# Splitting the probabilities and values of nine key tiles into float32r parts on GpSimd, in an eight-core transformer block

## The chip, the cores and the metric

The kernel runs on the eight cores of one Trainium2 chip, as one program without exchange between cores. Its time is the device time of the slowest core in microseconds, here as the median of the runs of a kernel. Engines are named as in the profile: PE multiplies matrices (PEld loads its weights), DVE is the vector engine, ACT the scalar engine, POOL is GpSimd and SP issues most of the DMAs.

## The reference, cut to what matters

One adaptive-layernorm transformer block over 2048 tokens of width 1024, all in float32. Attention is causal with 32 query heads of 32 dimensions in 8 groups that share keys and values; the feed-forward weights are 4-bit codes with a scale for each block of 64.

```
mod = silu(c) @ wmod                       # six rows: sa, ca, ga, sb, cb, gb
h = layernorm(x) * (1 + ca) + sa
q, k, v = h @ Wq, h @ Wk, h @ Wv           # q and k rotated
attn = softmax(causal(q @ k.T / sqrt(32)))
x = x + ga * ((attn @ v) @ Wo)
h = layernorm(x) * (1 + cb) + sb
x = x + gb * ffn(h)                        # relu(h Wg) * (h Wu), then Wd; each with a low-rank addition
Wg, Wu, Wd = NF4[codes] * absmax
```

## The kernel before

Each core owns two tiles of 128 tokens: tile number core (the low one) and tile 15 - core (the high one). It first computes keys and values of all 16 tiles (eight blocks of two), stores rotated keys and queries to scratch in a high and a low float32r part, then does attention for its own 256 tokens, then the feed-forward layer for them.

**Attention** goes group by group over the 8 key/value groups, each in 17 steps (STEPS): one step "low" (the own low tile), "high" 0, seven steps "var" (tiles that count for one of the two query tiles, by core) and "high" 1 to 8 (tiles that only the high query tile sees). PE's order is written out: at step s it does the scores of the step (float32r, keys carry a row with the maximum), in steps 0 to 8 also one score block of the next group for its row maxima (score_block), then the values of the step LAG before. ACT takes the exponential of each step's scores into one of four buffers pt, and in between applies lines of the decoder. DVE reduces the score blocks (row_max), one decoder operation behind each, then in order: copy_max, the division of the group before (divide), and the dot products of the late modulation tiles (dot_mods).

The value product of a step is a float32 matmul of pt (128 keys x 512 = 4 heads x 128 queries). A low or high tile has 64 weight columns (32 of values, 32 of ones for the sum of probabilities), a var tile 128 (both query tiles). GpSimd copies a group's values into v_fix and v_var (copy_values), one group ahead.

**Decoding.** Each weight tile of the feed-forward layer is a unit of 128x1024 codes (66 of them: gate, up, down for 22 tiles). A unit takes six Prelu lines on ACT and three operations on DVE (decode: clamp, combine, multiply by the scales). The first 33 units (STASHED = 11 tiles) are decoded ahead of the feed-forward stage and stored to a stash in device memory: six during the blocks, 24 in attention (three a group), three behind it; the other 33 are decoded during the feed-forward steps. ACT runs LEAD = 2 units ahead of DVE. SP loads a unit's codes into one of four buffers once the unit four before is decoded.

**Order around it.** GpSimd's queue also issues the loads of the late modulation tiles and of the eight tiles of Wo (two in each of the groups 4 to 7, near the beginning of the group). The output projection (L1321) waits for all eight tiles, and for its last k for the last division.

## Time and profile before

| what | value |
|---|---|
| median of 2 runs | 808.74 us (807.02 to 810.45) |
| profiled execution | 816.23 us, span of its slowest core (1) 814.1 us |
| spans of the cores | 790.2 to 814.1 us |
| busy, core 1 | PE 758.7, DVE 517.6, ACT 571.3, POOL 41.8 us |
| instructions | PE 2750, DVE 820, ACT 690, POOL 80 |
| moved by DMA | 153.58 MB, 189 GB/s |

A busy time is the union of an engine's instructions. Lines (L1280) are those of the kernel before. An arrow in brackets behind a row gives how long the engine stood idle before the instruction and what released it. The granted clock of PE is a share of full speed.

### The profile page before, as it was taken

The page shows a single profiled execution, that of the slowest core. Times are in us where ns is not written, and L with a number is a line of the kernel's source. Part 1 is how long each engine was busy: PE and PEld are TensorE (multiplying, and loading weights), DVE is VectorE, ACT ScalarE, POOL GpSimd, SP SyncE. Part 2 cuts the span into 40 slices and gives each one's busy share as a digit, 9 for nine tenths or more (in the row PEclk, how much of TensorE's full clock was granted, in tenths as well). Part 3 has the DMA queues.
Part 4 walks back from the last instruction along what each step waited for, and adds up shares of the span by engine and source line. Part 5 has one row for each costly group of instructions (what it writes and reads, how often), then busy time and mean ns, then how long its engine had stood idle before and what let it go on. Part 6 is the DMA issues. An engine that isn't in the chain of part 4 may idle for free.

```text
span 814.1 us, 8184 instructions; the slowest of 8 cores (790.2 to 814.1 us)
## 1 busy us (share of the span) xinstructions
PE 758.7 (93%) x2750; PEld 480.6 (59%) x2750; DVE 517.6 (64%) x820; ACT 571.3 (70%) x690; POOL 41.8 (5%) x80
## 2 busy tenths in 40 slices
PE   0679999999889999999999999599999999999997
PEld 0467888888654544544534434477676766667653
DVE  6688788565456999989999656544462646544002
ACT  1126767647059899899899789599999999993000
POOL 0001100002000110120220100000000000000000
PEclk9999889888579999999999998799898898989998
DMA  8897788539456968879969746726875746452001
GB/s 271 285 316 222 246 256 258 167 98 218 123 131 179 244 162 271 246 171 303 227 189 302 241 143 221 231 75 187 228 215 161 222 166 186 110 145 76 1 1 52
DMA packets 68970, 153.58 MB, mean 189 GB/s; under 512 B 8256, under 2 KB 37024, under 8 KB 67904
## 3 DMA queue, kind: packets, MB, share of 16 engines
q1 hardware_dynamic: 60576, 123.25, 51.8%
q0 software_dynamic: 6864, 24.53, 9.9%
q10 hardware_dynamic: 1488, 5.28, 2.0%
q8 instruction: 22, 0.36, 0.2%
q14 instruction: 20, 0.16, 0.1%
HBM read 126.52 MB, written 26.48 MB: 188 GB/s over the span
## 4 chain that ended last, share of the span: by engine, by line
PE 83%; DVE 7%; DMA 6%; ACT 2%; issue 1%; DVEq 0%; ACTq 0%
PE ps L1359 20%; PE ps L1280 14%; PE ps L1373 11%; PE ps L1182 7%; PE ps L1168 7%; PE ps L1258 4%; PE ps L1229 4%; PE ps L1261 3%; PE ps L1321 3%; PE ps L1363 3%; DMA wm_sb<-wmod_d 3%; DMA qs_sb<-mrow_sb 2%; PE ps L1223 2%; PE ps L1121 2%; ACT dec_sb L649 1%; PE ps L1134 1%
## 5 line engine op out<-in xcount | busy, mean ns | idle before, releaser
L649 ACT ACTIVATE dec_sb<-dec_sb,cuts_sb 128x1024 f32<-128x1024 f32 (+1 forms) x330 | 371.9, 1135 | 5.6
L1359 PE MATMUL ps<-h_sb,gu_ring_sb 128*128 128x256 f32 (+1 forms) x704 | 165.4, 396 | 0.0
L1359 PEld LDWEIGHTS ps<-h_sb,gu_ring_sb 128*128 128x128 f32 (+1 forms) x704 | 135.8, 196 | 22.8 <-issue 1.9
L765 ACT ACTIVATE pt_sb<-ps 128x512 f32<-128x512 f32 x136 | 81.3, 599 | 35.2 <-PE ps L1258 27.1
L1373 PE MATMUL ps<-d_ring_sb,x_sb 128*128 128x512 f32 (+1 forms) x176 | 90.5, 641 | 0.0
L1280 PE MATMUL ps<-pt_sb,v_fix_sb 128*64 128x512 f32 x160 | 86.2, 623 | 0.0
L1094 DVE SCALAR_TENSOR_TENSOR x_sb<-relu_sb,ps 128x256 f32<-128x256 f32 (+1 forms) x22 | 9.2, 420 | 119.4 <-ACT relu_sb L808 108.9
L832 DVE SCALAR_TENSOR_TENSOR dec_sb<-cod_sb,dec_sb 128x1024 f32<-128x1024 f32 (+1 forms) x66 | 80.5, 1220 | 1.6
L829 DVE TENSOR_SCALAR cod_sb<-cod_sb 128x1024 f32<-128x1024 int32 (+1 forms) x66 | 44.8, 679 | 46.8 <-ACT dec_sb L649 46.8
L649 ACT ACTIVATE dec_sb<-cod_sb,cuts_sb 128x1024 f32<-128x1024 int32 (+1 forms) x66 | 74.1, 1127 | 0.0
L870 DVE CUSTOM_DVE_ANT_0 wm_sb<-wm_sb,silu_c_sb 128x1024 f32<-128x1024 f32 x48 | 57.5, 1221 | 8.7 <-DMA wm_sb<-wmod_d 8.3
L1168 PE MATMUL ps<-h_sb,wkv_sb 128*128 128x256 f32 x224 | 59.7, 409 | 0.0
L1182 PE MATMUL ps<-wkv_sb,h_sb 128*128 128x256 f32 x224 | 59.2, 414 | 0.0
L1280 PE MATMUL ps<-pt_sb,v_var_sb 128*128 128x512 f32 x112 | 57.6, 595 | 0.0
L1373 PEld LDWEIGHTS ps<-d_ring_sb,x_sb 128*128 128x128 f32 (+1 forms) x176 | 31.1, 197 | 40.2 <-issue 39.2
L981 DVE TENSOR_REDUCE cand_sb<-ps 128x1 f32<-128x1024 f32 x32 | 39.0, 1218 | 23.9 <-PE ps L1223 23.9
L672 ACT ACTIVATE h_sb<-ps,mod_c_sb 128x256 f32<-128x256 f32 x56 | 31.4, 563 | 29.9 <-PE ps L1121 29.8
L1258 PE MATMUL ps<-qs_sb,ks_sb 97*128 97x512 f32 x112 | 51.4, 540 | 0.0
L1182 PEld LDWEIGHTS ps<-wkv_sb,h_sb 128*128 128x128 f32 x224 | 45.3, 210 | 6.4
L1261 PE MATMUL ps<-qs_sb,ks_sb 97*128 97x512 f32 x80 | 45.4, 567 | 3.7 <-DMA qs_sb<-mrow_sb 3.7
L1261 PEld LDWEIGHTS ps<-qs_sb,ks_sb 97*128 97x128 f32 x80 | 15.2, 190 | 54.7 <-issue 36.1
L1168 PEld LDWEIGHTS ps<-h_sb,wkv_sb 128*128 128x128 f32 x224 | 44.0, 207 | 5.5
(138 smaller groups left out, 885.6 us busy)
## 6 DMA issues: line engine op xcount, KB each, us to landing
stash<-dec_sb SPq DMA_DIRECT2D x33, 512.0 KB, 5.9
wm_sb<-wmod_d POOLq DMA_DIRECT2D x32, 512.0 KB, 8.1
scl_sb<-dscale_d SPq DMA_DIRECT2D x44, 256.0 KB
gu_ring_sb<-stash SPq DMA_DIRECT2D x22, 512.0 KB, 6.9
cod_sb<-gcodes_d SPq DMA_DIRECT2D x21, 512.0 KB, 6.5
cod_sb<-ucodes_d SPq DMA_DIRECT2D x21, 512.0 KB, 5.7
cod_sb<-dcodes_d SPq DMA_DIRECT2D x21, 512.0 KB, 7.5
wm_sb<-wmod_d SPq DMA_DIRECT2D x16, 512.0 KB, 7.0
```

The lines of the kernel that those rows point to most:

```text
L649: ins = act.activation(dec[b][0:rows, 0:cols], source[0:rows, 0:cols], ACT.Prelu, scale=scale, bias=cuts[0:rows, i:i + 1], alpha=alpha)
L765: act.activation(pt[at % PT_RING][:], st_ps[at % 2], ACT.Exp, scale=SCALE).then_inc(p_ready, 1)
L829: dve.tensor_scalar(clamped, code, LEAST, MOST, ALU.max, ALU.min).then_inc(clamp_done, 1)
L832: STT(chained, clamped, CHAIN_ZERO, chained, ALU.add, ALU.subtract).then_inc(t_done, 1)
L870: dve.tensor_tensor_reduce(w[:], w[:], silu_c[:], 1.0, 0.0, ALU.mult, ALU.add, mod_c[:, m, t:t + 1]).then_inc(mod_done, 1)
L1168: last = pe.matmul(kq_ps[use][:, part * OWN:(part + 1) * OWN], wkv[:, k, part * P:(part + 1) * P], h_of[b][:, k, :], start=(k == 0), stop= ...
L1182: last = pe.matmul(v_ps[b][:, t * DKV:(t + 1) * DKV], h_of[b][:, k, t * P:(t + 1) * P], wkv[:, k, DKV:2 * DKV], start=(k == 0), stop=(k == ...
L1258: last = pe.matmul(st_ps[at % 2], ks[b][:, first:first + P], q[t], start=(t == 0), stop=(t == 1))
L1261: last = pe.matmul(st_ps[at % 2], ks[b][:, j * P:(j + 1) * P], q[kind == "high"], start=True, stop=not diagonal)
L1280: pe.matmul(to, w, pt[at % PT_RING][:], start=(s < 2), stop=(s == NS - 1), skip_group_check=True).then_inc(p_used, 1)
L1359: last = pe.matmul(out, w[:, k * n:(k + 1) * n], h2[:, k, :], start=(k == 0 and u == G), stop=False, skip_group_check=True)
L1373: return pe.matmul(y_ps[t][:, half, :], x3[i % 3][0:n, t * P:(t + 1) * P], d_ring[i % D_RING][0:n, half * HALF:(half + 1) * HALF], start=( ...
```

## The change

It alters how the value products of the nine "high" tiles of a group are made, and who prepares them:

- GpSimd copies each probability tile pt into a float32r tile p_high and subtracts it from pt into p_low (split_p), once per high tile; the two operations and the value copies are chained by a semaphore. It does the same with the values: v_fix now has 128 columns: zeros, the high part of the values, the low part, and a block whose column 1 is one.
- PE does two float32r matmuls (p_high, p_low) against v_fix in place of one float32 matmul; all four products of the parts are added. The own low tile has its own 128-column weights own_v, the var tiles have theirs rearranged, so that every value product now writes 128 rows. LAG is 3, was 2. The value product of a high tile waits for GpSimd's p_split and no longer for the exponential alone.
- The division adds the two halves of the high tile's result (a copy and an addition, 32x512) and takes the sums from other rows.
- STASHED is 10: 30 units are stashed and 36 decoded in the feed-forward steps. Two units move between the blocks and attention; attention decodes 19 (2, 2, 3, 2, 2, 3, 2, 3 a group). SP loads units 10 and 11 ahead of the keys of group 2.
- GpSimd's queue: a group's splits and value copies come in step order, the modulation loads at step 7, and the tiles of Wo behind all splits of a group: (0, 1) after group 4, 2 after group 5, (3, 4, 5) after group 6, (6, 7) after group 7. Some buffers lie at other addresses.

```diff
--- before.py
+++ after.py
@@ -109,14 +109,15 @@
 
 
 G, U, DN = range(3)
-STASHED = 11
+STASHED = 10
 DIRECT = NF - STASHED
 UNITS = 3 * NF
 STASH_UNITS = 3 * STASHED
 UNITS_IN_BLOCK = (0, 0) + (1,) * (NBLK - 2)
-UNITS_IN_GROUP = (3,) * NKV
+UNITS_BETWEEN = 2
+UNITS_IN_GROUP = (2, 2, 3, 2, 2, 3, 2, 3)
 UNITS_BEFORE_X1 = (1, 2)
-assert sum(UNITS_IN_BLOCK) + sum(UNITS_IN_GROUP) <= STASH_UNITS
+assert sum(UNITS_IN_BLOCK) + UNITS_BETWEEN + sum(UNITS_IN_GROUP) <= STASH_UNITS
 
 
 def feed_order():
@@ -162,10 +163,12 @@
 MAX_AT = {s: j for j, s in enumerate(range(9))}
 TURN_AT = 10
 GATES_AT = 12
-LAG = 2
+V_COPIED_AT, LOADS_AT = 4, 7
+WO_AFTER_GROUP = ((0, 1), (2,), (3, 4, 5), (6, 7))
+LAG = 3
 QK = 3 * HD
 ROWS = QK + 1
-PT_RING = 4
+PT_RING, HIGH_RING = 4, 3
 GROUP_BUFS, V_BUFS = 3, 2
 WM_RING, WQ_RING = 4, 4
 XN_RING, RAW_RING = 3, 3
...
@@ -356,8 +363,9 @@
 
             return sum(2 if kind == "q" else 6 if b else 4 for i, (kind, b) in enumerate(KQ_USES[:use]) if i % 2 == use % 2)
 
+        splits = [(g, s) for g in range(NKV) for s, (kind, _) in enumerate(STEPS) if kind == "high"]
         units_of_block = np.cumsum((0,) + UNITS_IN_BLOCK).tolist()
-        units_of_group = (units_of_block[-1] + np.cumsum((0,) + UNITS_IN_GROUP)).tolist()
+        units_of_group = (units_of_block[-1] + UNITS_BETWEEN + np.cumsum((0,) + UNITS_IN_GROUP)).tolist()
         units_before_x1 = (units_of_group[-1] + np.cumsum((0,) + UNITS_BEFORE_X1)).tolist()
         step_of = {f: i for i, f in enumerate(FEED)}
         units_of_step = [units_before_x1[-1]]
@@ -498,6 +506,9 @@
                     if g == 0:
 
                         sp.wait_ge(row_in[0], DMA)
+                        for n in range(sent, units_of_group[0] + UNIT_BUFS):
+                            load_unit(n)
+                            sent = n + 1
                     if g + 2 < NKV:
                         if g % 2 == 0:
                             use = EARLY_USES + g // 2
@@ -564,6 +575,8 @@
 
             @block.gpsimd
             def _(pool):
+                chain = Chain(pool, pool_step)
+
                 def load_mod(i):
 
                     m, t = MOD_TILES[i]
@@ -592,11 +605,25 @@
                     b, own = g % V_BUFS, slice(g * HD, (g + 1) * HD)
                     if g >= V_BUFS:
                         pool.wait_ge(p_used, NS * (g - V_BUFS + 1))
-                    pool.tensor_copy(v_fix[b][:, :, 0:HD], v_all[:, 0:NFIX, own])
+                    pool.tensor_copy(own_v[b][:, 0:HD], v_all[:, 0, own])
+                    high = v_fix[b][:, :, HD:2 * HD]
+                    chain.link(pool.tensor_copy(high, v_all[:, 0:NFIX, own]))
+                    pool.tensor_tensor(v_fix[b][:, :, 2 * HD:3 * HD], v_all[:, 0:NFIX, own], high.bitcast(F32), ALU.subtract)
                     for m in range(2):
                         at = NFIX + m * NVAR
-                        last = pool.tensor_copy(v_var[b][:, :, 2 * m * HD:(2 * m + 1) * HD], v_all[:, at:at + NVAR, own])
+                        last = pool.tensor_copy(v_var[b][:, :, m * HD:(m + 1) * HD], v_all[:, at:at + NVAR, own])
                     last.then_inc(v_ready, 1)
+
+                def split_p(g, s):
+
+                    at, n = g * NS + s, splits.index((g, s))
+                    p, high, low = pt[at % PT_RING], p_high[n % HIGH_RING], p_low[at % PT_RING]
+                    pool.wait_ge(p_ready, at + 1)
+                    if n >= HIGH_RING:
+                        old = splits[n - HIGH_RING]
+                        pool.wait_ge(p_used, old[0] * NS + old[1] + 1)
+                    chain.link(pool.tensor_copy(high[:], p[:]))
+                    pool.tensor_tensor(low[:], p[:], high[:].bitcast(F32), ALU.subtract).then_inc(p_split, 1)
 
                 def load_ones(b):
                     pool.dma_start(ks[b][QK:ROWS, :], kones_d).then_inc(kones_in, DMA)
@@ -613,19 +640,24 @@
                 pool.wait_ge(kq_done, len(KQ_USES))
                 load_ones(2)
                 for g in range(NKV):
-                    if V_BUFS <= g + 1 < NKV:
-                        copy_values(g + 1)
-                    else:
-                        pool.wait_ge(st_done, NS * g + 1)
-                    for i in range(late_of_group[g], late_of_group[g + 1]):
-                        load_mod(i)
-                    if g >= NKV // 2:
+                    for s in range(NS):
+                        if STEPS[s][0] == "high":
+                            split_p(g, s)
+                        if s == V_COPIED_AT and V_BUFS <= g + 1 < NKV:
+                            copy_values(g + 1)
+                        if s == LOADS_AT:
+                            pool.wait_ge(st_done, NS * g + s)
+                            for i in range(late_of_group[g], late_of_group[g + 1]):
+                                load_mod(i)
+                    if g < NKV // 2:
+                        continue
+                    if g == NKV // 2:
                         for use in (EARLY_USES + 1, EARLY_USES + 2):
                             pool.wait_ge(roped_out[use % 2], DMA * stores_before(use + 2))
-                        for k in (2 * g - NKV, 2 * g - NKV + 1):
-                            if k == KD - 4:
-                                pool.wait_ge(v_ready, NKV)
-                            pool.dma_start(wo[k], wo_d[:, k, :]).then_inc(wo_in, DMA)
+                    for k in WO_AFTER_GROUP[g - NKV // 2]:
+                        if k >= KD - 5:
+                            pool.wait_ge(v_ready, NKV)
+                        pool.dma_start(wo[k], wo_d[:, k, :]).then_inc(wo_in, DMA)
                 for i in GB_TILES:
                     load_mod(i)
 
@@ -742,6 +774,7 @@
                 copy_kq(EARLY_USES)
                 lines([NBLK - 1])
                 copy_kq(EARLY_USES + 1)
+                lines([n + LEAD for n in range(units_of_block[-1], units_of_group[0])])
                 copy_kq(EARLY_USES + 2)
 
                 def store_max(g):
...
@@ -1012,23 +1053,23 @@
                         dve.wait_ge(o_copied, g)
                     if g < 2:
                         dve.wait_ge(roped_ready, EARLY_USES + 2 + g)
-                    chain.link(dve.transpose(turned[:], o))
+                    sums = slice(3 * HD, 4 * HD)
+                    by_block = lambda a: a.rearrange("p (b c) -> p b c", c=HD)
+                    chain.link(dve.transpose(turned[sums, :], o[sums, :]))
                     for t in range(2):
-                        sums = slice((2 * t + 1) * HD, (2 * t + 2) * HD)
-                        last = dve.reciprocal(rec_col[sums, :], turned[sums, :].rearrange("p (b c) -> p b c", c=HD)[:, :, 0])
+                        last = dve.reciprocal(rec_col[sums, t, :], by_block(turned[sums, :])[:, :, t])
                     chain.link(last)
+                    chain.link(dve.tensor_copy(turned[HD:2 * HD, :], o[2 * HD:3 * HD, :]))
+                    chain.link(dve.tensor_tensor(turned[HD:2 * HD, :], turned[HD:2 * HD, :], o[HD:2 * HD, :], ALU.add))
                     for t in range(2):
-                        sums = slice((2 * t + 1) * HD, (2 * t + 2) * HD)
-                        last = dve.transpose(rec[2 * t * HD:(2 * t + 1) * HD, :].rearrange("p (b c) -> p b c", c=HD),
-                                             rec_col[sums, :].unsqueeze(2).to_broadcast([HD, HALF // HD, HD]))
+                        last = dve.transpose(by_block(rec[t * HD:(t + 1) * HD, :]), rec_col[sums, t, :].unsqueeze(2).to_broadcast([HD, HALF // HD, HD]))
                     last.then_inc(rec_step, 1)
                     dve.wait_ge(rec_step, g + 1)
-                    for t in range(2):
-                        at = 2 * t * HD
+                    for t, ctx in enumerate((o[0:HD, :], turned[HD:2 * HD, :])):
                         for hh in range(HPG):
                             head = slice(hh * P, (hh + 1) * P)
-                            last = dve.tensor_tensor(ctx_t[hh * HD:(hh + 1) * HD, g, t * P:(t + 1) * P], o[at:at + HD, head],
-                                                     rec[at:at + HD, head], ALU.mult)
+                            last = dve.tensor_tensor(ctx_t[hh * HD:(hh + 1) * HD, g, t * P:(t + 1) * P], ctx[:, head],
+                                                     rec[t * HD:(t + 1) * HD, head], ALU.mult)
                     last.then_inc(o_copied, 1)
 
                 def gate_diagonal(gate, to):
@@ -1041,6 +1082,7 @@
                 for j in range(NMAX):
                     row_max(0, j)
                 copy_max(0)
+                decoded(range(units_of_block[-1], units_of_group[0]))
                 for g in range(NKV):
                     units = range(units_of_group[g], units_of_group[g + 1])
                     if g == NKV - 1:
@@ -1052,7 +1094,8 @@
                     for j in range(NMAX):
                         if g + 1 < NKV:
                             row_max(g + 1, j)
-                        decode(units[j // 3], j % 3)
+                        if j < 3 * len(units):
+                            decode(units[j // 3], j % 3)
                     if g + 1 < NKV:
                         copy_max(g + 1)
                     if 0 < g < NKV - 1:
@@ -1272,12 +1315,16 @@
                         pe.wait_ge(v_ready, g + 1)
                         if g >= 2:
                             pe.wait_ge(o_copied, g - 1)
-                    pe.wait_ge(p_ready, at + 1)
-                    if kind == "var":
-                        to, w = o, v_var[b][:, j, :]
+                    p, first, final = pt[at % PT_RING][:], s == 0, s == NS - 1
+                    if kind == "high":
+                        n = splits.index((g, s))
+                        pe.wait_ge(p_split, n + 1)
+                        pe.matmul(o, v_fix[b][:, j, :], p_high[n % HIGH_RING][:], start=False, stop=False, skip_group_check=True)
+                        last = pe.matmul(o, v_fix[b][:, j, :], p_low[at % PT_RING][:], start=False, stop=final, skip_group_check=True)
                     else:
-                        to, w = (o[0:2 * HD, :] if kind == "low" else o[2 * HD:4 * HD, :]), v_fix[b][:, j, :]
-                    pe.matmul(to, w, pt[at % PT_RING][:], start=(s < 2), stop=(s == NS - 1), skip_group_check=True).then_inc(p_used, 1)
+                        pe.wait_ge(p_ready, at + 1)
+                        last = pe.matmul(o, own_v[b][:] if kind == "low" else v_var[b][:, j, :], p, start=first, stop=False, skip_group_check=True)
+                    last.then_inc(p_used, 1)
 
                 def gate_row(gate, diagonal):
```

## Rows read from the trace of the kernel before

**Rows 1.** The cores: span and mean granted clock, the slowest one.

```profile
core 1: 814.1 us, clock 0.931
```

**Rows 2.** By stages, core 1: window, length, busy us (instructions) per engine, clock, DMA.

```profile
201.00:216.00 15.00, 12.02 (x41) 8.60 (x39) 11.57 (x18) 0.75 (x2) 0.00 (x0) 0.58 0.74 209
...
296.00:327.00 31.00, 31.00 (x109) 14.93 (x109) 29.71 (x45) 27.97 (x36) 3.00 (x6) 1.00 0.88 251
...
600.00:625.00 25.00, 25.00 (x89) 17.34 (x89) 12.96 (x15) 24.44 (x24) 0.53 (x1) 0.89 0.82 239
```

**Rows 3.** Groups of instructions on DVE, 266 to 451 us: count, busy us, mean ns.

```profile
L832 DVE SCALAR_TENSOR_TENSOR dec_sb<-cod_sb,dec_sb 128x1024 f32<-128x1024 f32 x18 | 22.8, 1267 | 0.0
L870 DVE CUSTOM_DVE_ANT_0 wm_sb<-wm_sb,silu_c_sb 128x1024 f32<-128x1024 f32 x18 | 21.1, 1220 | 0.2
L853 DVE TENSOR_TENSOR dec_sb<-dec_sb,scl_sb 128x1024 f32<-128x1024 f32 x12 | 14.5, 1211 | 0.0
```

**Rows 4.** Timeline of PE: start us, length us, instruction.

```profile
289.81 0.50 PE L1261 MATMUL ps<-qs_sb,ks_sb 97*128 97x512 f32 x1
...
291.24 0.51 PE L1261 MATMUL ps<-qs_sb,ks_sb 97*128 97x512 f32 x1
...
297.54 0.72 PE L1258 MATMUL ps<-qs_sb,ks_sb 97*128 97x512 f32 x2
...
312.34 0.80 PE L1261 MATMUL ps<-qs_sb,ks_sb 97*128 97x512 f32 x1
...
473.28 2.79 PE L1280 MATMUL ps<-pt_sb,v_fix_sb 128*64 128x512 f32 x6
```

**Rows 5.** Timeline of DVE at the beginning of two groups.

```profile
325.08 1.22 DVE L981 TENSOR_REDUCE cand_sb<-ps 128x1 f32<-128x1024 f32 x1 [0.59 <-PE ps L1223]
326.22 0.68 DVE L829 TENSOR_SCALAR cod_sb<-cod_sb 128x1024 f32<-128x1024 int32 x1
...
355.94 1.23 DVE L981 TENSOR_REDUCE cand_sb<-ps 128x1 f32<-128x1024 f32 x1 [0.68 <-PE ps L1223]
```

**Rows 6.** Timeline of DVE and POOL where their instructions meet.

```profile
194.38 2.19 DVE L903 TENSOR_TENSOR turned_sb<-raw_sb,cos_own_sb 128x512 f32<-128x512 f32 x1 [9.20 <-ACT raw_sb L686]
...
328.54 0.43 POOL L595 COPY v_fix_sb<-v_all_sb 128x288 f32<-128x288 f32 x1 [27.86 <-PE ps L1280]
328.65 1.39 DVE L832 SCALAR_TENSOR_TENSOR dec_sb<-cod_sb,dec_sb 128x1024 f32<-128x1024 f32 x1
328.90 1.69 POOL L598 COPY v_var_sb<-v_all_sb 128x224 f32<-128x224 f32 x2
```

**Rows 7.** Timeline of DVE: the division's first operation and what follows the division.

```profile
346.59 0.72 DVE L1015 STREAM_TRANSPOSE turned_sb<-ps 128x512 f32<-128x512 f32 x1 [0.22 <-DVE mrow_sb L1003]
...
351.74 1.23 DVE L870 CUSTOM_DVE_ANT_0 wm_sb<-wm_sb,silu_c_sb 128x1024 f32<-128x1024 f32 x1
```

**Rows 8.** Landing of the v_all tiles of Wo; timeline and chain of the output projection.

```profile
DMA to landing us min/median/max: 7.0/10.8/16.0
...
476.00 3.70 PE L1321 MATMUL ps<-wo_sb,ctx_t_sb 128*128 128x512 f32 x8
...
483.54 1.12 PE L1321 MATMUL ps<-v_all_sb,ctx_t_sb 128*128 128x512 f32 x2 [1.26 <-DVE ctx_t_sb L1030]
...
508.07 1.24 DVE y_t_sb L1073
```

**Rows 9.** Timeline between the blocks and attention, SP's queue and ACT.

```profile
204.39 0.43 SPq L394 DMA_DIRECT2D cod_sb<-gcodes_d  x1
...
226.37 0.60 ACT L686 ACTIVATE raw_sb<-ps 128x512 f32<-128x512 f32 x1 [24.61 <-PE ps L1134]
```

**Rows 10.** Timeline of ACT and chain on PE in the feed-forward stage.

```profile
552.11 1.13 ACT L649 ACTIVATE dec_sb<-cod_sb,cuts_sb 128x1024 f32<-128x1024 int32 x1
...
559.05 0.37 ACT L808 ACTIVATE relu_sb<-ps 128x256 f32<-128x256 f32 x1
...
559.95 1.05 PE ps L1363 x2
```

37 lines of the change are left out of this document (24 added, 13 removed).

## The prediction

> **What bounds the kernel now.** I read the cores first. Core 1 is the slowest, 814.1 us from first to last instruction [rows 1], and its profiled execution took 816.2 us, 7.5 more than the median 808.7. I add the differences below to both alike: the steps are sums of instruction times and hardly depend on which execution they are added to.
>
> Then the table by stages. Attention runs from about 230 to 476 us, the feed-forward stage from 524 to 790. In one window of attention three engines are nearly full at once: PE 31.0, DVE 29.7 and ACT 28.0 of 31 us [rows 2]. The chain of waits names PE, but a PE busy time includes modelled ends, so I read the group's cycle itself. The first row maximum of one key group starts at 325.08 and the next group's at 355.94 [rows 5], a period of **30.9 us**, and DVE waits only 0.6 us ahead of either. DVE's own work in that period, from its groups [rows 3, 5] and the division [rows 7]: eight maxima, 1.22 us long but with the next operation 1.15 after the start (9.2), the diagonal maximum and the small ones 1.7, three units at 0.68 + 1.22 + 1.21 = 3.1 (9.3; the combining operation's mean of 1.27 holds the collisions below), one division 5.15, three modulation dot products at 1.15 (3.5), together 28.9. The remaining 2.0 are waits for PE and semaphores. So PE and DVE share the bound: in steps 0 to 8 PE's score block and DVE's maximum plus decoding pace each other, in steps 9 to 16 PE and ACT do (1.43 us a step, rows 4) while DVE divides and does its dot products.
>
> **The change, part by part.**
>
> *The products on PE.* A single float32r product of 512 columns shows 0.50 us and two show 0.72 [rows 4], so one adds 0.22. The float32 product of a value step is two records; six records take 2.79 us, the last end included, 0.43 each [rows 4]. So nine key tiles go from 0.86 to 2 x 0.22 = 0.43 us, and the 128-column weights replace 64-column ones. PE gains 9 x 0.43 = **3.9 us a group** in columns, at most 9 x 0.7 = 6.3 with the exposed weight loads of the 1.43 us steps.
>
> *Decoding in attention.* 19 units in place of 24. Five groups have two units (DVE -3.1 us), two of the first seven still have three. On ACT a unit is 6.9 us [rows 10], so ACT has slack after the change.
>
> *The division.* DVE gets a copy and an add over 32 x 512 read from PSUM, neither in the trace. The nearest row is the transpose from PSUM, 0.72 us [rows 7]; two of them plus a chained semaphore each is **+1.5 us a group** (bounds 0.9 to 1.8). Without anything else a group is 30.9 - 3.1 + 1.5 = 29.3 us with two units and 32.4 with three. The 2.0 us of waits can shrink by about 1.2, as PE is no longer late: 28.1 and 31.2. This is DVE's floor.
>
> *Splitting on GpSimd.* Per high tile one copy and one subtraction of 128x512, with a chained semaphore between. The copy of 288 columns takes 0.43 us [rows 6]; 512 columns give 0.65 to 0.76. GpSimd has no two-input operation in this trace: it can't beat the copy, and reading two operands it should stay under twice that, 0.65 to 1.5. With 0.1 for the semaphore a split is 1.4 to 2.4 us; I take **2.0**, near the upper end, since the subtraction reads twice what the copy reads. The Trainium skill (GPSIMD Engine Reference, section 3.1, Elementwise — side-by-side cycle accounting) puts a two-input add at about 2.6 cycles an element against about one for the simplest body, by which the subtraction is an estimated 1.3 us and the split again 2.0; no run here shows it yet, and the low end would make the groups those of DVE's floor.
>
> Eight of the nine splits of a group are its last eight steps, so they form a run of 8 x 2.0 = 16 us. It can't start before the exponential of step 9, and PE can't pass the value step of tile 16, three steps into the next group, before it ends; four probability buffers let ACT run only that far ahead. From there to the next exponential of step 9 are six steps with score blocks. In the trace seven such steps take 312.34 - 297.54 = 14.8 us [rows 4], so six 12.7, less 0.4 for one product that is now short, plus 0.6 for the exponential: 12.9. This loop alone gives 28.9 us: level with DVE's floor, no slack on either.
>
> *The shared access to SBUF.* At 328.54 GpSimd copies; the decoder's operation that DVE starts at 328.65 takes 1.39 us against 1.22 alone, and the two copies queued behind take 1.69 in all instead of 0.69 [rows 6]: each waits until the other's instruction is over. So decoding, dot products and splits take turns. DVE's three dot products fall in the middle of the run: the run becomes 16 + 3.5 = 19.5 us and the loop 32.4. DVE waits about 0.5 + 0.95 + 0.95 = 2.4 us ahead of them (half an instruction, then whole ones), 1.0 for two decoder operations that meet the run's end and 0.8 for those that meet the next value copies. DVE: 28.1 + 4.2 = 32.3. Both ways a two-unit group takes **32.3 us, +1.4**, a three-unit one 35.4, +4.5. Seven groups: 5 x 1.4 + 2 x 4.5 = **+16 us**. Bounds: at the floor 5 x (-2.8) + 2 x 0.3 = -13; at splits of 2.6 us, 8 x 2.6 + 3.5 + 12.9 = 37.2, +44.
>
> How long the loser waits is open on one side. An addition on DVE at 194.38 took 2.19 us instead of 0.69 [rows 6] while six GpSimd copies ran one behind another: 1.5 us, several instructions long. The Trainium skill (SBUF — State Buffer, The single rule) says whoever issues first holds the shared pair for the whole instruction and the other fully blocks; by that a wait ends with one instruction, as in my 0.95, while by the row at 194.38 it may last several, and three dot products could then wait 5 us in place of 2.4, +2.6 a group.
>
> *The last group.* No maxima, so before PE sets it: 17 steps of 1.43 us, 24.3. After it: seven steps of 1.3 us, the exponential, then 16 us of splits, of which DVE's decoding of ready units takes some 3 to 4: 29, **+5 us** (-3 to +8).
>
> *Output weights.* The last two of the eight tiles of Wo are now issued behind the last split, on GpSimd's queue, and PE waits for all eight ahead of its first output product. Before, that product started at 476.00, half a microsecond behind the last values, paused for the division until 483.54, and DVE took the second half's result at 508.07 [rows 8]: 32.1 us. Issue 1.1 us less the 0.4 of the last products, landing 8 (7.0 to 16.0, median 10.8 for such tiles, rows 8), 32 products at 0.86, 1.5 for a PE clock that starts low: 37.7. **+6 us** (+4 to +14). Cover for it is only the division.
>
> *Between the stages.* ACT waits 24.6 us for the last query columns [rows 9]. The two units' codes are issued by 204.4 and land some 7 us later; 14 us of lines then end near 225, ahead of 226.37. Cost 0; if that cover fails, 1 to 3 us. Units 10 and 11 are then loaded behind SP's wait for the maximum row and ahead of the keys of group 2; ACT's first line can wait up to 4 us there, inside the first group's slow start: 0 to 2.
>
> *The feed-forward stage* decodes 36 units in place of 33. ACT is full there, 24.4 of 25 us [rows 2], and its relu of step 1 (559.05) comes just before PE's value for step 3 (559.95, rows 10). By the new table of units per step, relu of steps 2, 3, 7 and 18 comes level with PE's demand at the pace of this trace, none more than a microsecond late: **+1 us** (0 to +5). ACT's old idle time at the end covers the 3 x 6.9 = 21 us.
>
> Sum: 16 + 5 + 6 + 1 = +28 us: 808.7 + 28 = **837 us** (the profiled execution: 844).
>
> **Rivals.** *The floor.* GpSimd is quick (1.4 us a split) and port waits are small. Groups are 28.1 and 31.2: -13, last group -3, Wo +6, feed-forward +1, and one or two of port waits: -7, **802 us** (798 to 815). For it: copies of 0.43 us; against: the 1.39 and 1.69 us rows.
>
> *PE really was the bound* (the other side). If DVE's fullness is only PE's pace passed on, a group loses PE's 3.9 us: 8 x 3.9 = 31, less 7 for Wo and feed-forward: -24, **785 us**. It decides if DVE's 28.9 us can be compressed below 27; the 0.6 us waits of DVE for score blocks speak for it, its summed work against.
>
> *The run of splits alone.* Splits of 2.6 us, or PE's clock falling in the sparse eight steps: 37 us a group, +44, last +10, Wo +7: about **868 us**. From 201 to 216 us PE does score blocks at DVE's pace, 12.0 of 15 us busy, and the granted clock of that stretch is 0.58 [rows 2]; against it: in attention it stands at 1.00, and the sparse eight steps are followed by dense ones.
>
> **How the numbers follow.** Forecast 0.54 (its own range 820 to 858), floor 0.30, PE bound 0.06, split run 0.10. The range 800 to 862 leaves out PE's rival, half of the last and the forecast's and the floor's edges, some 2 in 10. About 2% (16 us) can be told from no change. Faster: 0.06. Same: the floor and a tenth left of the forecast, 0.37. Slower: 0.57.
>
> **What would show it.** A subtraction on GpSimd near 1.25 us and a split near 2.0. The period between first maxima: 32 us in two-unit groups, 35 in three-unit ones. DVE's dot products stretched from 1.22 to about 2 us. Value products of high tiles waiting for GpSimd, in pairs of 0.22 us. PE's first output product 8 to 9 us behind the last values, waiting for Wo. I am wrong if a period lies below 29 (then port waits are nothing and DVE's sum was padded), or if GpSimd's two-input operation is as cheap as its copy.

## The result and the profile after

The changed kernel is **slower: ratio 1.071** (1.065 to 1.077) to the kernel before. The medians of all are 873.02 us (12 runs) and 816.76 us (10 runs). The forecast had the sign and most of the mechanism, but said +28 us; the time is outside its range. In part of the executions the cores of one die run at a lower granted clock; they are left out of ratios, times and stages here, and a stage is the median over the other cores of a profile.

The profiled execution took 870.65 us. Its slowest core and two stretches of it, as in [rows 1, 2]: window, length, busy us (instructions) of PE, PEld, DVE, ACT, POOL, granted clock, DMA share, GB/s.

```profile
core 3: 868.6 us, clock 0.879
```
```profile
345.00:380.00 35.00, 30.07 (x111) 18.93 (x111) 32.36 (x41) 22.04 (x29) 25.89 (x27) 0.90 0.62 166
...
650.00:675.00 25.00, 25.00 (x87) 16.48 (x86) 11.92 (x14) 24.44 (x24) 0.53 (x1) 0.89 0.71 239
```

In attention PE was full at clock 1.00 [rows 2]; now it is busy 30 of 35 us at 0.90, DVE is the fullest engine, and GpSimd went from 3 of 31 to 26 of 35 us. In the feed-forward stage ACT is as full as before.

DVE's groups of instructions, 300 to 480 us (count, busy us, mean ns), answering to [rows 3]:

```profile
L903 DVE CUSTOM_DVE_ANT_0 wm_sb<-wm_sb,silu_c_sb 128x1024 f32<-128x1024 f32 x18 | 35.1, 1996 | 0.2
L1022 DVE TENSOR_REDUCE cand_sb<-ps 128x1 f32<-128x1024 f32 x20 | 24.2, 1211 | 0.0
...
L1071 DVE TENSOR_TENSOR ctx_t_sb<-turned_sb,rec_sb 32x128 f32<-32x128 f32 x20 | 17.6, 879 | 0.3
L865 DVE SCALAR_TENSOR_TENSOR dec_sb<-cod_sb,dec_sb 128x1024 f32<-128x1024 f32 x12 | 16.8, 1399 | 0.0
...
L1071 DVE TENSOR_TENSOR ctx_t_sb<-ps,rec_sb 32x128 f32<-32x128 f32 x20 | 5.6, 281 | 0.4
```

This table is the case in small. The two forms of line 1071 are the same product of the division; one reads PSUM and SBUF and takes 0.28 us, the other reads two SBUF tiles and takes 0.88. Dot products went from 1.22 [rows 3] to 2.00, the combining operation from 1.27 to 1.40, and the maxima, read from PSUM, stay at 1.21. Two operations with one SBUF input are longer too: the clamp went from 0.69 to 0.85 us, and the cast in the rotation of the queries from 0.43 to 1.38.

The end of a group, timeline of GpSimd, DVE and PE (start, length, idle time before it and its releaser), answering to [rows 5 to 7]:

```profile
358.41 0.61 POOL L625 CAST p_high_sb<-pt_sb 128x512 fp32r<-128x512 f32 x1 [4.76 <-ACT pt_sb L798]
...
359.11 1.27 POOL L626 TENSOR_TENSOR p_low_sb<-pt_sb,p_high_sb 128x512 fp32r<-128x512 f32 x1
...
359.81 0.28 DVE L1044 CAST mrow_sb<-ps 8x128 fp32r<-8x128 f32 x1 [1.92 <-PE ps L1285]
...
360.33 0.60 POOL L625 CAST p_high_sb<-pt_sb 128x512 fp32r<-128x512 f32 x1
...
361.46 0.69 DVE L1062 COPY turned_sb<-ps 32x512 f32<-32x512 f32 x1
...
362.18 0.68 DVE L1063 TENSOR_TENSOR turned_sb<-turned_sb,ps 32x512 f32<-32x512 f32 x1
...
364.25 0.50 PE L1322 MATMUL ps<-p_high_sb,v_fix_sb 128*128 128x512 f32 x1 [0.94 <-POOL p_low_sb L626]
...
364.35 1.17 DVE L1071 TENSOR_TENSOR ctx_t_sb<-ps,rec_sb 32x128 f32<-32x128 f32 x4
...
365.53 3.30 DVE L1071 TENSOR_TENSOR ctx_t_sb<-turned_sb,rec_sb 32x128 f32<-32x128 f32 x4
...
368.86 2.27 DVE L903 CUSTOM_DVE_ANT_0 wm_sb<-wm_sb,silu_c_sb 128x1024 f32<-128x1024 f32 x1
...
369.98 1.61 POOL L625 CAST p_high_sb<-pt_sb 128x512 fp32r<-128x512 f32 x1
...
371.68 2.14 POOL L626 TENSOR_TENSOR p_low_sb<-pt_sb,p_high_sb 128x512 fp32r<-128x512 f32 x1
...
373.77 1.60 POOL L625 CAST p_high_sb<-pt_sb 128x512 fp32r<-128x512 f32 x1
...
374.84 1.21 DVE L1022 TENSOR_REDUCE cand_sb<-ps 128x1 f32<-128x1024 f32 x1
```

A split is 0.6 + 1.27 us, one every 1.9. The eight of the run begin at 358.41 and end at 376.7, 18.3 us. PE's pairs of products wait 0.3 to 0.9 us for four of the eight. DVE's four products from two SBUF tiles last 3.3 us beside the splits. Where a dot product and a split meet, both are long (2.27; 1.61, 2.14). DVE waits 1.92 us for PE's turning of the maxima at 359.81 (1.92 again a group later). The next group's first maximum comes 34.6 us after this group's.

Output weights: chain of waits (start, length), then timelines of PE and DVE, answering to [rows 8]:

```profile
514.06 2.12 POOL p_low_sb L626
516.18 0.52 POOL v_all_sb L660
516.70 9.70 DMA v_all_sb<-wo_d
```
```profile
526.53 3.89 PE L1368 MATMUL ps<-wo_sb,ctx_t_sb 128*128 128x512 f32 x5 [9.08 <-DMA v_all_sb<-wo_d]
```
```profile
559.38 1.22 DVE L1116 TENSOR_TENSOR y_t_sb<-ps,gate_rows_sb 128x1024 f32<-128x1024 f32 x1 [2.91 <-PE ps L1368]
```

The last values end at 517.5. PE then waits 9.1 us for the last two tiles of Wo, issued behind the last split.

### The profile page after: what moved, and what is told of

It is laid out like the page before. It is cut to its first block, busy times and chain, and to the rows that moved or that the text cites. A ratio compares the mean times of both kernels' runs of the same rounds, so it can differ in the third digit from the quotient of the medians.

```text
span 868.6 us, 8445 instructions; the slowest of 8 cores (852.8 to 868.6 us)
## 1 busy us (share of the span) xinstructions
PE 749.9 (86%) x2750; PEld 511.4 (59%) x2750; DVE 570.2 (66%) x852; ACT 574.5 (66%) x690; POOL 219.6 (25%) x240
## 4 chain that ended last, share of the span: by engine, by line
PE 56%; DVE 20%; ACT 8%; DMA 6%; POOL 5%; issue 4%; SPq 0%; DVEq 0%; POOLq 0%; ACTq 0%
PE ps L1406 14%; PE ps L1420 9%; ACT dec_sb L681 7%; PE ps L1225 6%; PE ps L1211 6%; PE ps L1368 4%; PE ps L1326 3%; POOL p_low_sb L626 3%; DVE wm_sb L903 3%; DVE ctx_t_sb L1071 3%; PE ps L1410 2%; POOL p_high_sb L625 2%; DVE var_max_sb L1024 2%; DMA wm_sb<-wmod_d 2%; PE ps L1272 2%
## 5 line engine op out<-in xcount | busy, mean ns | idle before, releaser
L626 POOL TENSOR_TENSOR p_low_sb<-pt_sb,p_high_sb 128x512 fp32r<-128x512 f32 x72 | 104.5, 1452 | 5.8
L584 POOL DMA_DIRECT2D wm_sb<-wmod_d x32 | 17.2, 541 | 326.5 <-DVE mod_c_sb L903 169.9
L865 DVE SCALAR_TENSOR_TENSOR dec_sb<-cod_sb,dec_sb 128x1024 f32<-128x1024 f32 (+1 forms) x66 | 84.1, 1275 | 1.7
L862 DVE TENSOR_SCALAR cod_sb<-cod_sb 128x1024 f32<-128x1024 int32 (+1 forms) x66 | 47.9, 726 | 53.6 <-ACT dec_sb L681 53.5
L903 DVE CUSTOM_DVE_ANT_0 wm_sb<-wm_sb,silu_c_sb 128x1024 f32<-128x1024 f32 x48 | 72.2, 1524 | 8.1 <-DMA wm_sb<-wmod_d 7.9
L625 POOL CAST p_high_sb<-pt_sb 128x512 fp32r<-128x512 f32 x72 | 60.7, 843 | 58.7 <-ACT pt_sb L798 50.1
L1322 PE MATMUL ps<-p_high_sb,v_fix_sb 128*128 128x512 f32 x72 | 43.0, 597 | 33.4 <-POOL p_low_sb L626 33.4
L1420 PEld LDWEIGHTS ps<-d_ring_sb,x_sb 128*128 128x128 f32 (+1 forms) x176 | 31.2, 198 | 45.2 <-issue 38.7
L1301 PE MATMUL ps<-qs_sb,ks_sb 97*128 97x512 f32 x112 | 52.3, 551 | 2.5 <-ACT pt_sb L798 2.5
L1322 PEld LDWEIGHTS ps<-p_high_sb,v_fix_sb 128*128 128x128 f32 x72 | 17.2, 239 | 56.6 <-POOL p_low_sb L626 53.3
L1304 PE MATMUL ps<-qs_sb,ks_sb 97*128 97x512 f32 x80 | 47.5, 593 | 2.7 <-DMA qs_sb<-mrow_sb 2.7
```

What stands on the lines that cost most here:

```text
L625: chain.link(pool.tensor_copy(high[:], p[:]))
L626: pool.tensor_tensor(low[:], p[:], high[:].bitcast(F32), ALU.subtract).then_inc(p_split, 1)
L865: STT(chained, clamped, CHAIN_ZERO, chained, ALU.add, ALU.subtract).then_inc(t_done, 1)
L903: dve.tensor_tensor_reduce(w[:], w[:], silu_c[:], 1.0, 0.0, ALU.mult, ALU.add, mod_c[:, m, t:t + 1]).then_inc(mod_done, 1)
L1322: pe.matmul(o, v_fix[b][:, j, :], p_high[n % HIGH_RING][:], start=False, stop=False, skip_group_check=True)
L1420: return pe.matmul(y_ps[t][:, half, :], x3[i % 3][0:n, t * P:(t + 1) * P], d_ring[i % D_RING][0:n, half * HALF:(half + 1) * HALF], start=( ...
```

## The experiments

Two theories of the groups' time stand against each other. **T**: DVE's own work, with what it waits for the access to SBUF that it shares with GpSimd, sets the period. **L**: the run of eight splits holds PE, and through it everything. The variants ran on other chips than the result, where the kernel before takes about 790 us. "Six groups" is the sum of six periods between first maxima; "last two" runs from there to the last values; "Wo" to DVE's second half of the output projection; "FFN" to the end. All in us.

| kernel | time | ratio (95%) | six groups | last two | Wo | FFN |
|---|---|---|---|---|---|---|
| before | 790.3 | | 184.1 | 57.0 | 29.2 | 295.5 |
| changed | 855.7 | 1.085 (1.082-1.088) | 212.7 | 70.8 | 38.6 | 308.7 |
| new units only | 804.0 | 1.019 (1.015-1.022) | 185.7 | 56.7 | 29.2 | 306.8 |
| no splits | 794.5 | 1.006 (1.003-1.010) | 178.2 | 52.0 | 30.6 | 308.0 |
| splits nobody waits for | 853.4 | 1.078 (1.073-1.083) | 213.0 | 61.1 | 45.2 | 312.1 |
| sum in PSUM | 851.9 | 1.084 (1.071-1.097) | 206.2 | 70.9 | 37.9 | 309.9 |
| high tiles spread | 835.5 | 1.058 (1.055-1.062) | 199.1 | 60.5 | 39.4 | 308.7 |
| no subtraction | 815.5 | 1.036 (1.031-1.041) | 189.6 | 57.1 | 35.8 | 307.9 |
| LAG 4 | 854.1 | 1.080 | 211.1 | 71.5 | 37.3 | 308.3 |
| p_high by ACT | 841.1 | 1.064 (1.053-1.076) | 204.1 | 58.6 | 36.7 | 307.1 |
| scores repeated | 872.5 | 1.102 (1.095-1.109) | 219.4 | 71.4 | 36.9 | 311.9 |
| old units | 849.0 | 1.075 (1.072-1.079) | 217.1 | 70.7 | 38.2 | 297.4 |
| Wo early | 852.0 | 1.082 (1.074-1.089) | 212.2 | 70.6 | 29.8 | 310.1 |
| before, wide weights | 783.5 | 0.990 (0.988-0.993) | 176.1 | 53.1 | 29.3 | 295.5 |

(Times are medians; that of the kernel before is one execution. Wide weights were measured twice; these are from the second. The ratio of LAG 4 is of two executions to three, with no interval.)

**The change again**, and the kernel before again for its stages.

> The changed kernel unaltered, as the control for the runs beside it. In the first set of experiments, run on a chip where the kernel before takes 792 us, all three kernels with 36 units in the feed-forward stage took 312 us from the second half of the projection to the end, so a ratio of 1.08 to 1.10 is expected here in place of 1.07.

> The kernel before itself, for its stages on the chip on which the variants ran: its time there is 790 us. Expected: periods of 30.9 us on six groups as in the first profile (186 us), 52 us from the first maximum of the group before last to the last values, 30 from there to DVE's second half of the output projection, 298 to the end; PE's granted clock 1.00 in attention and PE without a pause there.

The difference, 65 us, is +28.6 in six groups, +13.8 in the last two, +9.4 at Wo, +13.2 in the feed-forward stage and -0.5 ahead of attention.

**No splits, and splits that nobody waits for.** The first keeps the layout and the units and makes one float32 product of a high tile:

```diff
-                        pe.wait_ge(p_split, n + 1)
-                        pe.matmul(o, v_fix[b][:, j, :], p_high[n % HIGH_RING][:], ...)
-                        last = pe.matmul(o, v_fix[b][:, j, :], p_low[at % PT_RING][:], ...)
+                        pe.wait_ge(p_ready, at + 1)
+                        last = pe.matmul(o, v_fix[b][:, j, :].bitcast(F32), p, ...)
```

The second adds GpSimd's two operations to that, at the same steps, on other data. ACT waits for the last of them only ahead of the feed-forward stage; the tiles of Wo stay behind them in GpSimd's queue:

```diff
+                    p, high, low = silu_c[:, 0:HALF], p_high[0], p_high[1]
+                    chain.link(pool.tensor_copy(high[:], p))
+                    pool.tensor_tensor(low[:], p, high[:].bitcast(F32), ALU.subtract).then_inc(p_split, 1)
```

> The changed kernel without the splits of the probabilities: the value product of a high tile is one float32 product of the probabilities with the 128-column weights of both value parts (the result stays the same). Everything else stays: 19 units in attention, the longer division, the late Wo. Both theories: dot products and the four products of the division return to 1.22 and 1.2 us, two-unit groups to DVE's floor of 28 to 29 us, three-unit ones to 31 to 32; 10 us late for Wo is then the main loss: ratio 0.99 to 1.01. If the ratio stays above 1.03, something other than the splits makes the kernel slow.

> The kernel without splits (one float32 product with 128-column weights, 795 us, six periods 178 us) to which GpSimd's 72 copies and subtractions are given back, but on a row of constants and a buffer of their own, so that no product waits for them: they use the shared access to SBUF and nothing else. Theory T (most of what the splits cost is DVE held up at the shared access): six periods rise to about 205 of the changed kernel's 213, ratio 1.05. Theory L (most of it is PE waiting for the run of splits): 180 to 185, ratio 1.01.

**Six groups take 213.0 us where no product waits for the splits**, and 212.7 in the changed kernel, against 178.2 without them. PE waits in these groups for DVE's maxima and for nothing of GpSimd's (waited, times, longest; 262 to 440 us, core 5):

```profile
PE ps L1266 <- DVE cand_sb L1022: 31.9, 5, 10.7
```

So DVE's hold-up alone is enough for the length of these groups, as T has it; L's 180 to 185 is refuted. The nearly equal times (853.4 and 855.7, against 794.5) say less: behind the six groups the kernel in which nobody waits gains 9.7 us in the last two and loses 6.6 at Wo and 3.4 in the feed-forward stage. Its output products wait longer for the tiles that stand behind the splits:

```profile
507.03 5.12 PE L1366 MATMUL ps<-wo_sb,ctx_t_sb 128*128 128x512 f32 x6 [15.13 <-DMA v_all_sb<-wo_d]
```

DVE's groups, 262 to 440 us, core 5, first of the kernel without splits, then with splits that nobody waits for, then of the changed kernel:

```profile
L1022 DVE TENSOR_REDUCE var_max_sb<-ps 128x8 f32<-128x1024 f32 x20 | 24.3, 1215 | 0.2
L901 DVE CUSTOM_DVE_ANT_0 wm_sb<-wm_sb,silu_c_sb 128x1024 f32<-128x1024 f32 x18 | 21.1, 1221 | 0.2
...
L1069 DVE TENSOR_TENSOR ctx_t_sb<-turned_sb,rec_sb 32x128 f32<-32x128 f32 x28 | 7.9, 281 | 0.4
```
```profile
L903 DVE CUSTOM_DVE_ANT_0 wm_sb<-wm_sb,silu_c_sb 128x1024 f32<-128x1024 f32 x15 | 28.5, 1943 | 0.1
...
L1024 DVE TENSOR_REDUCE var_max_sb<-ps 128x8 f32<-128x1024 f32 x18 | 21.8, 1213 | 0.2
L1071 DVE TENSOR_TENSOR ctx_t_sb<-turned_sb,rec_sb 32x128 f32<-32x128 f32 x20 | 20.3, 1016 | 0.3
```
```profile
L903 DVE CUSTOM_DVE_ANT_0 wm_sb<-wm_sb,silu_c_sb 128x1024 f32<-128x1024 f32 x15 | 28.3, 1930 | 0.1
...
L1071 DVE TENSOR_TENSOR ctx_t_sb<-turned_sb,rec_sb 32x128 f32<-32x128 f32 x20 | 17.3, 867 | 0.3
```

The products from two SBUF tiles take 0.28 us without splits: it is not their operands that are slow but their company. The account of a group, changed kernel less no splits, (212.7 - 178.2) / 6 = 5.8 us: three dot products x 0.71 = 2.1; four products x 0.59 = 2.3; decoding, about 2.3 units x (0.12 + 0.11 + 0.17) = 0.9, with 1332, 1419 and 856 ns against 1215, 1312 and 682 in the same two profiles. Together 5.3 of 5.8. The rotation in each of the first two groups is 3.0 us longer as well (6.9 against 3.9), though these groups grow by no more than the others. Waiting itself shows its cost in the last two groups: 70.8 us against 61.1, where the last group has no maxima and the splits themselves are the queue.

**The sum of the two halves left in PSUM**, so that all eight products read one SBUF tile:

```diff
-  chain.link(dve.tensor_tensor(turned[HD:2 * HD, :], turned[HD:2 * HD, :], o[HD:2 * HD, :], ALU.add))
+  chain.link(dve.tensor_tensor(o[HD:2 * HD, :], turned[HD:2 * HD, :], o[HD:2 * HD, :], ALU.add))
```

> The changed kernel, but the division writes the sum of the two halves back to PSUM, so that its last four products read PSUM and one tile of SBUF, as in the kernel before, and no longer two tiles of SBUF. In the changed kernel these four take 3.3 to 3.9 us together in place of 1.2 beside GpSimd's splits. Theory T (DVE's work and its waits for the shared access set the period of a group): about 2.5 us less in each of seven groups, 17 us, ratio to the kernel before near 1.05. Theory L (the run of eight splits holds PE, DVE's waits cost nothing themselves): at most 3 us, ratio stays at 1.07. Both: the four products are back at 1.2 us.

All eight products take 282 ns on average, 2.3 us a group less on DVE; a group falls by 1.1 only. T had said 17 us and L at most 3: the time falls by 3.8, nearer to L. The waits of PE for splits grow: 24.1 us with the sum in PSUM, 17.1 in the changed kernel, 262 to 440 us, core 5 (waited, times, longest):

```profile
PE ps L1322 <- POOL p_low_sb L626: 24.1, 26, 1.9
```
```profile
PE ps L1322 <- POOL p_low_sb L626: 17.1, 22, 1.8
```

So the run of splits stands close behind DVE: half of what DVE saves is lost to it.

**High tiles spread** between the var tiles, so that no eight splits follow one another:

```diff
-STEPS = [("low", 0), ("high", 0)] + [("var", i) for i in range(NVAR)] + [("high", j) for j in range(1, NFIX)]
+STEPS = [("low", 0), ("high", 0)] + [step for i in range(NVAR) for step in (("var", i), ("high", i + 1))] + [("high", NFIX - 1)]
```

> The changed kernel with another order of the 17 steps: the seven var steps lie between high ones (low, high, then var and high in turn, high) in place of eight high steps in a row. GpSimd's work is the same but spread over the group. Theory L (the run of eight splits holds PE): the run is gone, periods fall from 35 to 30 to 32 us, 25 us less. Theory T (DVE's work and its waits for shared access): the decoding now meets the splits in every step, periods stay at 34 to 37 us, change within 8 us of the changed kernel.

Six groups fall by 13.6 us, the last two by 10.3 and the time by 20: L had said 25, T at most 8. PE's waits for splits are gone (1.4 us in all), its waits for DVE's maxima are 28.8, and dot products still take 1917 ns. DVE gains a little by the new order too: its four products take 710 ns in place of 867 and the clamp 676 in place of 856. With the run away a group is 33.2 us, and DVE is busy 196 to 199 of 210 us.

**No subtraction**: p_low is a second copy, so the low part of the probabilities is left out and replaced by a wrong one; only the work of GpSimd changes.

```diff
-  pool.tensor_tensor(low[:], p[:], high[:].bitcast(F32), ALU.subtract).then_inc(p_split, 1)
+  pool.tensor_copy(low[:], p[:]).then_inc(p_split, 1)
```

> The changed kernel, but GpSimd's subtraction of each probability tile is a second plain copy (the low part is left out: p_low holds the probabilities themselves, so the output is not the reference's). The split falls from 1.95 to about 1.3 us, the run of eight from 15.8 to 10.4. Theory L: 5 us less in each group, 35 us in all. Theory T: DVE's about ten waits a group get shorter by 0.3 to 0.6 us each, 3 to 4 us a group, 20 to 28 us in all. What is left above the kernel without splits is the price of sharing with plain copies alone.

40 us back, 23 of them in six groups. The second copy takes 764 ns on average, where the subtraction took 1415; dot products fall from 1930 to 1539 ns and the four products from 867 to 519. GpSimd's time beside DVE is the currency, and both theories gain from it.

**LAG 4**, one line.

> The changed kernel with LAG 4 in place of 3: PE does one more step of scores and one more score block of the next group before it needs the split of the same tile. Theory L (the run of eight splits holds PE up at the end of a group): a period falls by the 1.5 us of that step, 7 x 1.5 = 10 us, ratio 1.07. Theory T (DVE's work and its waits for the shared access set the period): unchanged, 1.084.

1.6 us in six groups, 1.6 in the whole, although PE's waits for splits fall from 17.1 us to 5.9 in the same stretch (262 to 440 us, core 5): T again.

```profile
PE ps L1322 <- POOL p_low_sb L626: 5.9, 11, 0.9
```

**p_high written by ACT**, GpSimd only subtracts:

```diff
+                        if STEPS[s][0] == "high":
+                            act.activation(p_high[n % HIGH_RING][:], st_ps[at % 2], ACT.Exp, scale=SCALE)
                         act.activation(pt[at % PT_RING][:], st_ps[at % 2], ACT.Exp, scale=SCALE).then_inc(p_ready, 1)
```

> The changed kernel with p_high written by ACT as a second exponential of the same scores, with float32r output; GpSimd only subtracts. Same four products. Theory L and theory T alike: a split on GpSimd falls from 1.9 to about 1.35 us, as much as where the subtraction became a copy, so the same gain of 30 to 38 us, ratio 1.04. Rival A (ACT becomes the bound of the sparse steps): two exponentials of 0.6 us and 0.7 lines of 1.15 us are 2.0 us a step, as long as a split was, so the end of a group is as late as before and only the waits of DVE shrink: 0 to 10 us gained, ratio 1.075.

Between: 9 us in six groups, 12 in the last two, 15 in the time. Both theories expected more. The subtraction alone is still 1.52 us on average and keeps dot products at 1865 ns, and PE now waits 13.2 us for ACT's exponentials, of which there are two of 0.64 us in a high step: part of rival A.

**Scores repeated** four times in seven steps of each group, to fill PE's pauses.

> The changed kernel, and in steps 10 to 16 PE repeats the product of the scores four times into the same place (same result): 0.9 us more of work for PE in each of seven steps that it spends waiting for splits. Rival C (part of the loss is PE's granted clock, 0.85 to 0.90 in attention against 1.00 before, because of these pauses): the clock goes back towards 1.00 and the time falls by 5 to 15 us, ratio 1.07. If PE's pauses and clock there decide nothing: unchanged within 3 us of the changed kernel, 1.084. If these steps are in truth PE's: up to 7 x 6 us more, ratio 1.13.

Neither: +17 us, of which the median core shows 10, 6.7 in six groups and 3.2 in the feed-forward stage. From 300 to 440 us PE is busy 32 of 35 us and its granted clock 0.91 to 0.94 instead of 0.81 to 0.90, but a group is 1.1 us longer. Most of the 6 us added to each group fit into the pauses. As the added work could hide a small gain, the kernel whose splits nobody waits for says more: from 220 to 430 us its granted clock is 0.92 to 0.93 on all cores, in the changed kernel 0.85 to 0.89, and six groups take equally long. The lower clock isn't what makes the groups long.

**Units.** The new table of units alone on the kernel before, and the old table on the changed kernel.

> The kernel before with nothing but the new schedule of units: 30 stashed, two decoded between the stages, 19 in attention, 36 in the feed-forward steps. DVE loses 3.1 us in five groups and PE nothing. If DVE's sum sets the period (T for the kernel before): 28 us in two-unit groups, 12 to 15 us less, ratio 0.982 to 0.985, less up to 3 us for the fuller feed-forward stage. If PE sets it: periods stay near 30 us, ratio 0.995 to 1.005.

> The changed kernel with the unit table of the kernel before: 33 stashed, none between the stages, three in each group, 33 in the feed-forward steps. T: two-unit groups get 3.1 us longer, 15 us in attention, and more waits for access, up to 20; L: nothing in attention. The feed-forward stage returns from 312 to about 294 us on this chip, where PE isn't throttled. So T: within 6 us of the changed kernel; L: 18 us below it.

Two units a group instead of three leave the groups of the kernel before where they were (185.7 against 184.1): there **PE alone set the period**. In the changed kernel four more units in six groups cost 4.4 us, where 3.1 each would be 12. The waits of DVE for PE to turn the maxima say why (waited, times, longest; 230 to 432 us, core 5), for the changed kernel, the same with old units, and the kernel without splits:

```profile
DVE mrow_sb L1044 <- PE ps L1285: 8.0, 5, 1.9
```
```profile
DVE mrow_sb L1044 <- PE ps L1285: 0.7, 2, 0.3
```
```profile
DVE mrow_sb L1042 <- PE ps L1283: 10.1, 6, 1.9
```

A two-unit group leaves DVE nothing to decode behind its last maxima, and it waits up to 1.9 us there, with splits or without; with three units the wait is nearly gone. So of the 3.1 us of a unit saved, 1.8 come back as a wait.

The feed-forward stage loses 11.3 us with the new table on the kernel before and gains 11.3 with the old one on the changed kernel. The reason is in the waits of its PE, changed kernel, core 5, from 555 us:

```profile
PE ps L1420 <- DVE x_sb L1137: 6.9, 4, 2.1
...
DVE x_sb L1137 <- ACT relu_sb L841: 102.9, 18, 11.6
```

The kernel before has no such wait of PE. ACT is full either way, so the relus behind its decoder lines come 1 to 2 us late, four times: 6.9 us. Behind two of the four the next products are longer as well (3.52 and 2.53 us, where four otherwise take 1.98), and the granted clock from 650 to 780 us is 0.97 to 0.99 in place of 1.00 with old units; what each adds to the rest of the 11 us was not separated.

**Wo early**: its last two tiles are issued at step 7 of the last group.

> The changed kernel, but the last two tiles of Wo are issued at step 7 of the last group, ahead of its eight splits. The stretch from the last value product to DVE's first operation on the second half of the projection was 42 us in the changed kernel and 32 in the one before. Expected by the trace: 9 us less, ratio near 1.06. If other things hold the projection (the division, ACT's lines), 3 us or less. T and L say the same here.

The stretch falls by 8.8 us to what it was before, the time by 4. The feed-forward stage takes 1.4 more; the interval of the ratio, 1.074 to 1.089, is too wide to say where the rest went.

**Mends together.** The changed kernel with spread tiles, sum in PSUM, Wo early and old units; and the kernel with ACT's p_high and the first three of these.

> The changed kernel with four mends at once: high tiles spread between the var tiles, the division's sum kept in PSUM, the last two tiles of Wo issued at step 7 of the last group, and the 33 units of before (three a group, none between). If the causes are separate, the gains add: 7 + 20 + 4 + 7 = 38 us off 855.7, ratio 1.036. If spreading and the three-unit groups meet on DVE, they don't: 15 to 25 us off, ratio 1.055.

> The kernel in which ACT writes p_high, with the first three of these mends (spread, sum in PSUM, Wo) and the units of the changed kernel. If the gains add (20 for ACT's p_high, 7 + 20 + 4), the time is 805, ratio 1.02: splitting by GpSimd then costs nearly nothing more than the feed-forward stage's ten. If DVE's 28 to 29 us of own work plus any collision is the floor: 815 to 820, 1.035. A three-unit group has 36 us of work on ACT (26 exponentials of 0.6, three units of 6.9), which forbids less than 36 us in two of the eight groups.

The first took 841.3 us, but its granted clock from 560 to 650 us is 0.81, where the changed kernel has 0.98 to 1.00, and its feed-forward stage 316.2 us with the units that took 297.4. The 18 cores of its executions with a mean granted clock of 0.93 or more took 810 to 825 us, median 816, against 849 of the changed kernel: 33 of the 38 us. In the six groups the gains don't add. They take 207.1 us, 5.6 less than in the changed kernel, at a clock of 0.90 to 0.93 (0.85 to 0.89 there); the single edits make 15.7 (13.6 by spreading, 6.5 by the sum, less 4.4 for the units). There the second expectation holds.

The second took 816.8 us in one execution, 1.03 of before, with six groups in 195.2 and DVE busy 194 to 196 of 210 us: the gains end at DVE. Its three-unit groups took 34.0 and 34.7 us, less than the 36 that the expectation took for the least. No version with splits came below the kernel before.

**Wide weights on the kernel before.** No splits, no new units; the low and the high tiles get weights of 128 columns with zeros, as the var tiles have:

```diff
-  to, w = (o[0:2 * HD, :] if kind == "low" else o[2 * HD:4 * HD, :]), v_fix[b][:, j, :]
-  pe.matmul(to, w, pt[at % PT_RING][:], start=(s < 2), ...)
+  w = own_v[b][:] if kind == "low" else v_var[b][:, j, :] if kind == "var" else v_fix[b][:, j, :]
+  pe.matmul(o, w, pt[at % PT_RING][:], start=(s == 0), ...)
```

> The kernel before with one edit: the weights of the low and high tiles have 128 columns (zeros beside the 64), as the var tiles' always had, so that every value product writes 128 rows; no splitting, same division, same 33 units and schedule. Theory W (the kernel before was bound by PE in attention, and part of that is a cost of the 64-column products): the period of a group falls from 30.9 to about 29.3 us, where DVE's own 28.9 stands, six periods from 186.7 to 176, the time by 12: ratio 0.985. Rival: what made the kernel without splits run at 29 us a group was LAG 3 and two units a group, not the width: periods stay at 30.9, ratio 1.00.

> The kernel before with 128-column weights for the low and high tiles, again, for an interval: the first call left one undisturbed run, 781.2 against 789.2 to 791.2. Theory W: 0.985 to 0.99, beyond what the measurement can mistake; rival: 1.00, and the first was a chance.

781.2 us at first, in one execution, against 789.2 of the fastest of before, and 0.990 (0.988 to 0.993) when measured again: the fastest kernel of the study, by one per cent, and the one part of the change worth keeping. A group falls from 30.7 to 29.4 us, the level of DVE's own 28.9. Moving two of its units ahead of attention gave nothing more:

> The same with 128-column weights, and two units decoded between the stages, 22 in attention (3, 2, 3, 3, 2, 3, 3, 3), 33 in all as before. If DVE's work is now the bound of a group, the two groups with two units save 3 us each: another 6 us, ratio 0.978. If PE is still the bound, nothing: the same ratio as with the wide weights alone (0.985). If the two units lie late ahead of attention, up to 3 us worse than that.

(785.1 us in one execution, six groups 176.9 in both; DVE's wait of 1.9 us is back in its two-unit groups.)

## Why the prediction was right or wrong

| term | forecast | result's chip, cores 4 to 7 | variants' chips |
|---|---|---|---|
| seven groups and the last | +21 | +40.5 | +42.4 |
| output weights | +6 | +7.2 | +9.4 |
| between the stages | 0 | +0.1 | -0.5 |
| feed-forward stage | +1 | +9.9 | +13.2 |
| sum | +28 | +58 | +65 |

**Right.** A split at 2.0 us (1.9). The division's new copy and addition at +1.5 (0.69 + 0.68, chained). The dot products stretched from 1.22 to about 2 us (2.00): three of them wait 2.3 us, priced at 2.4; the dearer reading of the row at 194.38 [rows 6] didn't come true. Splits' run of 19.5 us (18.3). DVE in turn with GpSimd as what sets the group, nothing between the stages, and the output weights as a new wait, with landing 9.7 in place of 8.

**Wrong in the shared access.** The step failed in its list of operations: it counted decoding and dot products, and forgot the division that the change itself touches. By routing half of the result through the SBUF tile turned, the change made four of DVE's eight products two-input operations in the midst of the run of splits: 0.6 us more each, 2.3 us a group. The decoding it counted was priced at 1.8 us and measured 0.9. The Trainium skill (SBUF — State Buffer, Who interferes with whom) states that a DVE instruction with two SBUF inputs contends with a GpSimd instruction that reads SBUF, and that one with at most one such input, outside the two-port modes, does not; the 0.88 and 0.28 us of the two forms of line 1071, and the unmoved maxima, agree. The clamp and the cast, with one SBUF input each, did move; whether they run in such a mode no run shows. The same list should have held the rotation of the first two groups, 3.0 us longer each time.

**Wrong in the loop's other part.** The 12.9 us from the end of the run to the next exponential of step 9 (at 393.0) came out as 16.3, since its six steps with score blocks are DVE's, and those had become longer. Each bound was computed with the other at rest. With both, a two-unit group is 34.6 and not 32.3.

**Wrong in DVE's floor.** "The 2.0 us of waits can shrink by about 1.2" failed in the two-unit groups. DVE waits 1.92 us there for PE to turn the maxima, where it waited 0.54 before (first row, kernel before; second, kernel without splits):

```profile
346.09 0.28 DVE L1003 CAST mrow_sb<-ps 8x128 fp32r<-8x128 f32 x1 [0.54 <-PE ps L1242]
```
```profile
325.85 0.28 DVE L1042 CAST mrow_sb<-ps 8x128 fp32r<-8x128 f32 x1 [1.92 <-PE ps L1283]
```

The splits don't cause it. The two-unit groups without splits took 28.7 to 29.0 us in the trace's fourth and fifth period, not 28.1.

**Wrong in the last group.** It and the group ahead of it were forecast at +6.4 and came out at +13.9. Against the kernel without splits they cost 18.8 us on the variants' chips: 9.1 also where nobody waits, 9.7 by waiting.

**Wrong in the feed-forward stage.** "None more than a microsecond late" took the pace of the old trace for granted. The relus come 1 to 2 us late at four steps, ACT being full, and 6.9 us of waits of PE stand behind them. ACT's idle time at the end is no cover for work that is due in the middle. +1 measured +10 to +13.

**The kernel before.** PE and DVE were said to share the bound. PE alone had it (new units alone shorten no group), with DVE little more than a microsecond behind (29.4 with wide weights, against 30.7). PE's gain could be cashed for those 1.3 us only, and wide weights get them without any split.

**Rivals.** The floor (802) and PE's rival (785) fell with the first comparison of groups. The run of splits alone came nearest in time, 868, with the wrong reason: a group is 34.6 to 37.4 us with splits at 1.9 us, and takes as long with nobody waiting. PE's clock did fall, but at a clock of 0.92 to 0.93 the groups are as long.

What stays open: how much of a changed group is the run of splits. DVE's hold-up is enough for its length, but relieving DVE alone (sum in PSUM) gave 6.5 us in six groups, relieving PE alone (LAG 4) 1.6, and spreading the splits 13.6. The two lie so close that no single edit prices either.
